# Where two norms, four maxima passes and four half projections run in a fused block on eight cores

## The edit

- The maxima of quad 5 leave the place between scans 36 to 39; they now follow the norm of block 0. Those of quad 4 go from there to between the norm of block 1 and quad 6.
- Blocks 6 and 7: VectorE keeps the statistics (`ln_stat1`). The normalization, gamma and the addition are three GpSimd passes (`ln_g`). VectorE's addition also gave the row sums; for these two blocks a ScalarE pass with an accumulator gives them.
- The projections of blocks 6 and 7 are split in halves of 512 columns, which stand between pairs of the first eight folds.

```diff
-        HALVES = [13, 16, 19, 21, 24, 26, 31, 33, 36, 38]
+        HALVES = [13, 16, 19, 21, 24, 26, 31, 33]
...
+                def ln_g(b):
+
+                    o = osl(b)
+                    g.wait_ge(l_rs1, b + 1)
+                    g.tensor_scalar(o[:], o[:], mv1[:, b, 0:1], rs1[:, b:b + 1], ALU.subtract,
+                                    op1=ALU.mult).then_inc(l_n, 1)
+                    g.wait_ge(l_n, 2 * (b - NDIR) + 1)
+                    g.tensor_tensor(o[:], o[:], gbc[:], ALU.mult).then_inc(l_n, 1)
+                    g.wait_ge(l_n, 2 * (b - NDIR) + 2)
+                    g.wait_ge(l_xb, b + 1)
+                    g.tensor_tensor(xsl(b)[:], xsl(b)[:], o[:], ALU.add).then_inc(l_add, 1)
...
                 for b in range(NDIR, NHALF):
                     add_beta(b)
                     rstd1(b)
+                    ln_g(b)
                     rstd2(b)
...
-                w_out(6)
+                w_out(6, (0,))
                 fold_fc(2)
                 fold_fc(3)
+                w_out(6, (1,))
                 trans(3)
-                w_out(7)
-                for n in range(4, 8):
-                    fold_fc(n)
+                fold_fc(4)
+                fold_fc(5)
+                w_out(7, (0,))
+                fold_fc(6)
+                fold_fc(7)
+                w_out(7, (1,))
                 trans(4)
                 trans(5)
...
                     z_place(b)
+                    if NDIR <= b < NHALF:
+
+                        s.activation(zsl(b), xsl(b)[:], AF.Identity, accum_out=sum2[:, b:b + 1]).then_inc(l_sum, 1)
+                        s.wait_ge(l_sum, b - NDIR + 1)
                     s.activation(zsl(b), xsl(b)[:], AF.Square, scale=-float(D), bias=sum2[:, b:b + 1],
...
                     if n in HALVES:
                         i = HALVES.index(n)
-                        amax_q([0, 1, 2, 3, 5][i // 2], i % 2)
+                        amax_q(i // 2, i % 2)
                 ln(0)
-                amax_q(4, 0)
-                amax_q(4, 1)
+                amax_q(5, 0)
+                amax_q(5, 1)
                 ln(1)
-                for q in (6, 7):
+                for q in (4, 6, 7):
                     amax_q(q, 0)
                     amax_q(q, 1)
...
                     if norm:
                         ln_stat1(b)
                     fold_fc(n)
-                    if norm:
-                        ln_gamma(b)
                     fold_fc(n + 1)
                     amax_p(p - 2, 0)
-                    if norm:
-                        ln_add(b)
```

More of the change, by code:

```diff
@@ L227, in build_nc @@
         l_add = sm("l_add")
+        l_n = sm("l_n")
+        l_sum = sm("l_sum")
         l_sq2 = sm("l_sq2")
@@ L685, in w_in, with w_out @@
                         mm.then_inc(f_full, 1)
-                def w_out(b):
+                def w_out(b, halves=(0, 1)):
                     if b % 4 == 0:
@@ L699, in w_out @@
                         t.wait_ge(f_free, WG)
-                    for h in range(2):
+                    for h in halves:
                         if b in EORD[1:]:
@@ L1189, in ln_add @@
                     a = xsl(b)
-                    v.wait_ge(l_t, b + 1)
+                    v.wait_ge(l_t, b + 1 if b < NDIR else b + 1 - (NHALF - NDIR))
                     v.wait_ge(l_rs1, b + 1)
```

## The computation

```python
x = layernorm(x + attn(x)); x = layernorm(x + ffn(x))     # x: (2, 8192, 1024)
# attn: a recurrence over the sequence between two projections, then a norm
h = x @ W_in.T + b_in;  s = s * decay + B_p * h_t;  y = C_p * s
out = y @ W_out.T + b_out
attn = (out - mean) / sqrt(var + 1e-5) * gamma + beta
# ffn: int8 fake quantization, so each weight needs its maximum first
scale = max(abs(W)) / 127;  Wq = clip(round(W / scale), -128, 127) * scale
h = gelu(x @ Wq_fc.T + b_fc + 2 * lora_fc)                # 1024 -> 4096
h = h @ Wq_proj.T + b_proj + 2 * lora_proj                # 4096 -> 1024
```

## Where the time went without the edit

| | |
|---|---|
| median of 3 runs | 675.43 us (674.23 to 677.51) |
| profiled execution | 674.83 us, span of its slowest core 673.3 us |
| busy: TensorE, VectorE, ScalarE, GpSimd | 619.3, 342.2, 283.9, 184.2 us |
| TensorE busy, 100 to 110 us and 110 to 120 us | 6.03 and 6.46 of 10 us |
| TensorE busy, 200 to 210 us | 6.18 of 10 us |
| TensorE busy, 220 to 250 us | 29.53 of 30 us |
| granted clock, 110 to 120 us | 0.71 |
| VectorE busy, 190 to 200 and 220 to 250 us | 9.87 of 10 and 29.5 of 30 us |

### One profiled run, no edit

How to read it: one execution, slowest core, us unless ns; L and a number is a source line. 1 busy time by engine, 2 the same in 40 slices (tenths; PEclk the granted TensorE clock), 3 DMA queues, 4 the chain that set the end, 5 groups by cost and what they waited for, 6 DMA issues and landing times.

```text
span 673.3 us, 8814 instructions; the slowest of 8 cores (668.7 to 673.3 us)
## 1 busy us (share of the span) xinstructions
PE 619.3 (92%) x2857; PEld 280.5 (42%) x2914; DVE 342.2 (51%) x365; ACT 283.9 (42%) x353; POOL 184.2 (27%) x225
## 2 busy tenths in 40 slices
PE   1899896889887998999999999999999999999995
PEld 0344342434333443444444444444444444444442
DVE  0649976986699997787663212243412222000232
ACT  1356652457798848932066610026650004441000
POOL 5314332444221000223342373234410233000130
PEclk9989997989899999999999999999999999999998
DMA  8999999766666889776634301224200211000111
GB/s 112 173 254 298 223 270 336 273 228 199 210 249 196 335 253 279 256 168 210 210 127 134 117 32 62 94 94 157 94 32 32 89 68 63 1 0 1 63 62 63
DMA packets 20498, 102.99 MB, mean 153 GB/s; under 512 B 2659, under 2 KB 2787, under 8 KB 17510
## 3 DMA queue, kind: packets, MB, share of 16 engines
q1 hardware_dynamic: 18582, 91.94, 40.2%
q0 software_dynamic: 1872, 10.49, 9.6%
HBM read 91.93 MB, written 20.97 MB: 168 GB/s over the span
## 4 chain that ended last, share of the span: by engine, by line
PE 74%; DVE 8%; issue 6%; DMA 4%; ACT 3%; POOL 2%; another core or an unknown queue 1%; DVEq 0%; POOLq 0%; ACTq 0%
PE pO L793 31%; PE pF L772 29%; PE pF L683 4%; DMA xr<-xTt 4%; PE pF L750 2%; PE pF L707 2%; DVE samax L1088 2%; PE pF L793 2%; DVE srb L1081 2%; ACT ub L910 2%; DVE wfc L1140 1%; PE pO L707 1%; PE pO L741 1%; PE pF L721 1%
## 5 line engine op out<-in xcount | busy, mean ns | idle before, releaser
L772 PE MATMUL pF<-ybuf,wfc 128*128 128x512 bf16 x1002 | 226.1, 380 | 1.2
L793 PE MATMUL pO<-wpj,G 128*128 128x512 bf16 x942 | 217.4, 379 | 2.1 <-DVE lnr L1205 1.2
L975 ACT ACTIVATE G<-pF,sv,sscal 128x512 bf16<-128x512 f32 x128 | 99.2, 775 | 200.4 <-PE pF L772 197.3
L772 PEld LDWEIGHTS pF<-ybuf,wfc 128*128 128x128 bf16 x1024 | 100.2, 98 | 120.3 <-issue 1.7
L793 PEld LDWEIGHTS pO<-wpj,G 128*128 128x128 bf16 x960 | 93.8, 98 | 113.8 <-issue 1.6
L1205 DVE SCALAR_TENSOR_TENSOR lnr<-pO,sscal,lnr 128x1024 f32<-128x1024 f32 x13 | 16.7, 1283 | 180.1 <-PE pO L793 171.0
L683 PE MATMUL pF<-xr,win 128*128 128x512 bf16 x314 | 74.4, 396 | 20.1 <-DMA xr<-xTt 16.8
L683 PEld LDWEIGHTS pF<-xr,win 128*128 128x128 bf16 x320 | 31.6, 101 | 62.3 <-issue 29.4
L599 POOL TENSOR_SCALAR lnr<-lnr,rs,nb 128x1024 f32<-128x1024 f32 x14 | 16.7, 1192 | 103.5 <-DMA lnr<-aspill 64.7
L1081 DVE TENSOR_TENSOR_SCAN srb<-decay,carry,ub 128x512 f32<-128x512 f32 x32 | 40.0, 1275 | 7.8 <-ACT ub L910 4.9
L910 ACT ACTIVATE ub<-pF,cbb,cb 128x512 bf16<-128x512 f32 x40 | 30.8, 769 | 30.7 <-PE pF L683 30.7
(11 more groups left out here) (104 smaller groups left out, 522.5 us busy)
## 6 DMA issues: line engine op xcount, KB each, us to landing
rawp<-wpjP SPq DMA_DIRECT2D x9, 2048.0 KB, 10.9
rawq<-wfcQ SPq DMA_DIRECT2D x8, 2048.0 KB, 30.5
rre<-wpjP SPq DMA_DIRECT2D x16, 512.0 KB, 17.2
lnr<-xtok SPq DMA_DIRECT2D x14, 512.0 KB, 4.6
aspill<-lnr SPq DMA_DIRECT2D x14, 512.0 KB, 3.6
lnr<-aspill SPq DMA_DIRECT2D x14, 512.0 KB, 3.3
yout<-lnr SPq DMA_DIRECT2D x13, 512.0 KB, 2.6
xr<-xTt POOLq DMA_DIRECT2D x5, 1024.0 KB, 18.8
```

The lines of the kernel that those rows point to most:

```text
L772: mm = t.matmul(fb(n), qdst(q)[:, k, 128 * m:128 * m + 128], ybuf[tt][:, k, :], start=(k == 0), stop=(k == NCH - 1))
L793: return t.matmul(pR(b)[:, 512 * h:512 * h + 512], G[:, gslot(m), 128 * (b % 4):128 * (b % 4) + 128], pdst(m)[:, 512 * h:512 * h + 512], s ...
L975: s.activation(G[:, p, :], fb(n), AF.Gelu, bias=col(C_BFC, m), scale=sscal[:, 1:2]).then_inc(f_free, 1)
```

## Forecast, written ahead of the run

TensorE was taken to bound the kernel (619.3 of 673.3 us busy). Gains of 0.5 (maxima), 1.6 (block 7's transpose, including first folds) and 0.5 (VectorE's relief) sum to 2.6 us: 675.4 to 672.8 us, range 668 to 677.

## Timing with the edit

Run time went up by 1.2%.

The change made the kernel slower: 1.0125 times the time before (95% interval 1.0075 to 1.0174), with a median of 685.6 us beside 676.47 us. Timed again, the same kernel took 682.41 us beside 675.5 us, a ratio of 1.0100 (1.0051 to 1.0149). The profiled execution of the first timing took 688.95 us. In it the clock of cores 4 and 5 was at 0.81 already at 50 us, ahead of everything that the change touches, and they were the two slowest, so the stage is read from the other cores.

The account below looks back on a forecast made before the run.

Parts of the forecast that it names:

- GpSimd's first pass of "about 1.2 us": Norms of blocks 6 and 7: the first of three GpSimd passes, taken as about 1.2 us, the others 2.36 us each.
- the chain from block 6's sums to block 7's transposes: Blocks 6 and 7: with two more ScalarE and three GpSimd passes replacing VectorE's turn, 20 to 21 us long.
- behind it TensorE is busy without a pause: After block 7's transpose: TensorE works on without waiting, so VectorE's relief is worth only 0.5 us.
- The way to the slower side that the forecast named: Blocks 6 and 7: added passes run serially and block Gelus, transpose 4 us later, 679 us; chance of slower 0.11.
- The transposes come sooner by 1.6 us: Block 7's transpose: about 1.6 us sooner, including the gain of the first folds.
- The first folds, 1.5 to 2 us: First folds: W_out halves fill two TensorE waits, gaining 1.5 to 2 us; the transposes' 1.26 us wait remains or grows.
- VectorE's relief behind the transposes, 0.5 us: Behind block 7's transpose: VectorE, losing 5.1 us of work in blocks 6 and 7, brings 0.5 us.
- The maxima bring nearly nothing: Ahead of the fused stage: moved maxima gain 0 to 1 us, as the third eviction still waits for block 8's store.
- The "up to 7 us" without that store: Third eviction: were it not held by block 8's store, up to 7 us faster still, 666 us.

## Afterwards

### Why the prediction was wrong

The forecast was 672.8 us, a small gain, with a chance of 0.11 for a loss; the kernel took 685.6 us, and 682.4 us when timed again. (The first timing holds an execution of 688.95 us in which two cores ran at a clock of 0.81 before anything that was changed.) The main cause is the norm of blocks 6 and 7 on GpSimd, and in it the first of its three passes, 3.79 us long: it makes the chain to block 7's transposes longer and starves TensorE there. With the norms alone changed the kernel took 1.0094 times as long as before (1.0058 to 1.0130), as with the whole change (1.0125 and 1.0100). With the norms alone put back on VectorE it took 1.0031 times as long (0.9998 to 1.0064), and with the norms left on GpSimd but that pass written in a faster form 1.0028 times (1.0000 to 1.0057). The 0.3% left over are hardly clear of nothing, and whether they belong to the halves or to the new order stays open.

- **The term that failed first: GpSimd's first pass of "about 1.2 us".** It was sized by the pass of later blocks, which multiplies and adds on the same 128x1024 floats (1192 ns in the page before). The new pass subtracts and multiplies, and takes 3.79 to 3.80 us. So the chain from block 6's sums to block 7's transposes, forecast at 20 to 21 us, was 24.2 us on core 7 (21.7 before on that core). With the pass written as multiply-add it took 1.19 us, and the chain 22.0 us: above the forecast even so. The Trainium skill, "GPSIMD Engine Reference", section "4.1 Engine selection", calls one-input operations there roughly line-rate. The 1.19 us form may be read so, beside the 1.21 to 1.28 us of VectorE's passes over as many floats; the 3.79 us form, with one tensor input as well, can't be, and the measurement decides.
- **The step that failed with it: "behind it TensorE is busy without a pause".** It took the work behind the transposes as fixed in length. Behind the longer wait (7.38 us on core 7, 1.78 us before) the clock was low: granted 0.83 from 200 to 220 us (0.91 before), a mix of its two levels, 2.4 and 1.2 GHz, and the eight matmuls behind took 3.62 us instead of 1.89. From those transposes to that of W_proj's maximum TensorE needed 41.8 us, not 39.1, so nearly half the loss came after the chain had ended. In every core of every kernel read, a wait of 3.6 to 7.5 us there was followed by 1.4 to 3.0 us of such loss, and one of 1.2 to 1.8 us by none. Even with the fast form, where a wait of 3.6 to 5.3 us remains, it needed 41.0 us. The way to the slower side that the forecast named (the passes add up and block the Gelus, 4 us) was this mechanism, with the clock left out.
- **The transposes come sooner by 1.6 us: wrong in sign.** They came 3.4 us later in the median (217.5 against 214.1 us). Even with the fast form they were at 214.6 us: taking VectorE out of the stage didn't help, since GpSimd's passes with two more ScalarE passes took longer than VectorE's turn had. ScalarE stood 4.25 us for GpSimd on core 7.
- **The first folds, 1.5 to 2 us: too large.** From the first fold to block 5's transposes the halves won 0.9 us in the median (16.5 to 15.6 us, with the norms on VectorE). The wait between the transposes grew from 1.26 to 2.43 us, as foreseen. The gain was spent at the load of W_proj's first quad, which waits for the last half: VectorE then waited up to 3.5 us for it.
- **VectorE's relief behind the transposes, 0.5 us: not seen.** From block 7's transposes to that of W_proj's maximum TensorE needed 39.0 to 39.1 us on every core with the norms on VectorE, and on no core less with them on GpSimd.
- **The maxima bring nearly nothing: held.** TensorE's wait moved from 111.35 us to 127.75 us and grew from 5.27 to 9.69 us (core 0 before, core 7 after), because the store of block 8, issued at 103.3 us, took 23.6 us behind the loads of W_fc. First transposes started at 131.3 to 133.8 us with either order. The "up to 7 us" without that store was wrong in size: with the stores of blocks 8 and 9 issued by GpSimd the wait ahead of block 11 fell to 1.6 us or less, but the next store held the next eviction for 3.9 to 5.7 us, and 1.5 us were left at the first fold in the median. On the three cores that set the time nothing was left, and the kernel took 682.79 us.

### What to carry to other kernels

Before work goes to an engine that looks idle, lay out the chain that it stands in, and take the length of every pass from a row with the same operations; a row with the same shape isn't enough. A longer wait of TensorE costs what it delays, and then the low clock behind it: on core 7 the wait grew from 1.8 to 7.4 us, of which 3.5 us were delay, and the low clock took 3.0 us more (2.7 in the median). An early arrival at a wait is no gain: the halves, the new order and the moved stores each brought TensorE sooner to the next wait, and each lost most of it there. And where the slowest core is the metric, look at that core as well as at the median.

### What the runs showed of the hardware

- GpSimd's TENSOR_SCALAR on 128x1024 floats, in place, with two 128x1 operands, took 3.79 to 3.80 us as subtract and multiply, and 1.19 to 1.20 us as multiply and add, in every core read.
- A store of 512 KB issued on GpSimd's queue at 105.1 us, while SyncE's queue was full of loads, landed after 12.2 us; a load of the same size issued by SyncE at 105.0 us in the same execution took 23.2 us. Over the cores such stores took 12.2 to 13.4 us on GpSimd's queue, and 21.4 to 25.9 us on SyncE's when issued at 102.3 to 103.7 us in the full change.
- On cores 4 and 5 the granted clock was 0.81 from 50 to 180 us in one execution, and a run of eight matmuls took 2.27 us, not 1.89; on the other two cores of that die the clock was 1.00 from 50 to 100 us. It began ahead of anything that was changed.
- Ahead of block 7's transposes, TensorE's waits of 3.6 to 7.5 us (48 cores) were followed by a stretch 1.4 to 3.0 us longer than after waits of 1.2 to 1.8 us (16 cores). The length of the wait alone doesn't give the cost: eight matmuls took 3.62 us behind a wait of 3.64 us, and 2.41 us behind one of 7.5 us.
